# Graph attention: the first batch's projections reordered, its stores and loads interleaved by need, and one load of values moved behind the regrouping

**Profiler page.** One profiled execution on the slowest core, in us unless ns is written; L12 is line 12 of the kernel. 1 busy time (PEld: TensorE's weight loads), 2 busy tenths in 40 slices (PEclk: granted clock), 3 DMA queues, 4 the chain that ended last, 5 costly groups with the idle time before them and its releaser, 6 DMA issues.

```text
span 1170.6 us, 24964 instructions
## 1 busy us (share of the span) xinstructions
PE 1102.6 (94%) x9344; PEld 799.3 (68%) x9344; DVE 981.7 (84%) x1716; ACT 1046.0 (89%) x1876; POOL 431.3 (37%) x359
## 2 busy tenths in 40 slices
PE   6499999999999999999999999999999999999895
PEld 5267777677776777677776777767777777766653
DVE  4389989788988889889888898989899898888873
ACT  3399999999999999989999999999999999998983
POOL 3012344432344442244442334444233444332434
PEclk9599999999999999999999999999999999999998
DMA  9976689967896788967899678886888669974433
GB/s 332 346 208 190 216 277 275 283 177 238 271 310 209 224 253 267 296 209 213 276 297 284 185 221 271 281 280 183 261 259 307 220 175 297 282 204 117 119 83 98
DMA packets 157622, 277.95 MB, mean 237 GB/s; under 512 B 15680, under 2 KB 87872, under 8 KB 157504
## 3 DMA queue, kind: packets, MB, share of 16 engines
q1 hardware_dynamic: 157504, 276.36, 76.2%
HBM read 126.36 MB, written 82.84 MB: 179 GB/s over the span
## 4 chain that ended last, share of the span: by engine, by line
PE 32%; ACT 23%; DVE 21%; SPq 9%; DMA 8%; issue 6%; POOL 0%; DVEq 0%; POOLq 0%; ACTq 0%
ACT neg_logits L714 12%; DVE neg_logits L833 11%; PE attn L592 10%; PE ring L563 9%; ACT probs_T L767 8%; SPq L331 8%; DMA probs_T<-turned_probs 6%; PE score L534 5%; DVE turned_probs L848 5%; DVE probs_T L900 3%; PE ring L611 2%; PE ring L473 2%; PE ring L484 1%; ACT proj_out L696 1%; DMA q_parts<-q_out 1%
## 5 line engine op out<-in xcount | busy, mean ns | idle before, releaser
L833 DVE CUSTOM_DVE_ANT_0 neg_logits<-score,adj_log 128x1024 f32<-128x1024 f32 x512 | 616.1, 1211 | 109.0 <-PE score L534 105.1
L714 ACT ACTIVATE neg_logits<-neg_logits,neg_max 128x1024 f32<-128x1024 f32 x512 | 594.4, 1161 | 48.9 <-DVE neg_max L833 48.0
L563 PE MATMUL ring<-ident,neg_logits 128*128 128x128 f32 x3072 | 450.7, 277 | 8.4 <-ACT probs_T L767 3.0
L563 PEld LDWEIGHTS ring<-ident,neg_logits 128*128 128x128 f32 x3072 | 352.4, 141 | 148.3 <-issue 96.5
L767 ACT COPY probs_T<-ring 128x512 f32<-128x512 f32 x640 | 352.3, 588 | 18.5 <-PE ring L563 17.0
L534 PE MATMUL score<-k_stack,q_early 128*128 128x512 f32 x768 | 264.8, 433 | 34.1 <-DVE neg_max L833 18.8
L592 PE MATMUL attn<-probs_T,v_sb 128*32 128x256 f32 x4096 | 262.2, 385 | 1.0 <-ACT probs_T L767 1.0
L981 POOL COPY inv_wide<-inv_sum 128x256 f32<-128x256 f32 x64 | 25.5, 399 | 562.4 <-DVE inv_sum L855 562.4
L951 POOL TENSOR_SCALAR adj_log<-adj_log 128x1024 f32<-128x1024 f32 x64 | 178.0, 2782 | 148.6 <-DMA adj_log<-adj 148.6
L592 PEld LDWEIGHTS attn<-probs_T,v_sb 128*32 128x32 f32 x4096 | 114.2, 110 | 89.5 <-issue 35.1
L848 DVE STREAM_TRANSPOSE turned_probs<-neg_logits 128x1024 f32<-128x1024 f32 x128 | 158.8, 1241 | 15.1 <-DMA probs_T<-turned_probs 12.0
(11 more groups left out here) (59 smaller groups left out, 833.8 us busy)
## 6 DMA issues: line engine op xcount, KB each, us to landing
probs_T<-turned_probs SPq DMA_DIRECT2D x512, 128.0 KB, 3.8
adj_log<-adj SPq DMA_DIRECT2D x64, 512.0 KB, 5.8
k_stack<-k_parts SPq DMA_DIRECT2D x32, 1024.0 KB, 6.3
k_parts<-proj_out SPq DMA_DIRECT2D x56, 512.0 KB, 5.4
q_parts<-proj_out SPq DMA_DIRECT2D x56, 512.0 KB, 4.5
q_early<-q_parts SPq DMA_DIRECT2D x32, 512.0 KB, 5.0
x_raw<-xT SPq DMA_DIRECT2D x16, 512.0 KB, 5.1
q_early<-q_parts SPq DMA_DIRECT2D x32, 256.0 KB, 4.0
```

The source lines that it names most:

```text
L563: mm = nc.tensor.transpose(bank[:, k * P:(k + 1) * P], neg_logits[j % LSLOTS][:, kt * P:(kt + 1) * P], ident[:])
L714: nc.scalar.activation(neg_logits[j % LSLOTS][:], neg_logits[j % LSLOTS][:], ACT.Exp, bias=neg_max[j % LSLOTS][:], scale=-1.0, accum_out=r ...
L833: nc.vector.tensor_tensor_reduce(neg_logits[j % LSLOTS][:], score[j % 2][:], adj_log[(QT * g + t) % ADJ_SLOTS][:], -1.0, NEVER, ALU.add, A ...
```

**Starting point.**

| What | Value |
| --- | --- |
| median of 3 runs | 1171.52 us (1163.33 to 1172.15) |
| profiled execution, its own time | 1172.36 us |
| its span | 1170.6 us |
| PE (TensorE matmul) busy | 1102.6 us, 94% |
| ACT (ScalarE) busy | 1046.0 us, 89% |
| DVE (VectorE) busy | 981.7 us, 84% |
| POOL (GpSimd) busy | 431.3 us, 37% |
| chain that ended last: PE, ACT, DVE | 32%, 23%, 21% |
| chain that ended last: SyncE's queue, DMA | 9%, 8% |

**Computes.**

```python
q = (x @ Wq.T + bq).reshape(b, n, H, DK).transpose(0, 2, 1, 3)
k = (x @ Wk.T + bk).reshape(b, n, H, DK).transpose(0, 2, 1, 3)
v = (x @ Wv.T + bv).reshape(b, n, H, DK).transpose(0, 2, 1, 3)
logits = jnp.einsum('bhqd,bhkd->bhqk', q, k) / np.sqrt(DK)
logits = logits + jnp.log(jnp.clip(adj, ADJ_MIN, None))[:, None, :, :]
attn = jax.nn.softmax(logits, axis=-1)
out = jnp.einsum('bhqk,bhkd->bhqd', attn, v)
out = out.transpose(0, 2, 1, 3).reshape(b, n, d) @ Wo.T + bo
return _layer_norm(x + out, gamma, beta)
```

**Modification.** The eight query and key projections of batch 0 are made in the order of `FIRST_ORDER`, as (half of the tokens, output), over six banks of PSUM. The second half of x is loaded and split ahead of the query weights. The stores of the first six projections, of the queries only the first pair's tokens, are issued ahead of the loads of keys and queries for the first pair; the stores of all other queries stand behind those loads. The first unit waits for the key stores and the first pair's query stores, unit 12 for the rest. One adjacency load goes behind the stores. In the main loop, the load of quad 1's values at a batch's first pair is issued behind the regrouping instead of before it. The splits of the third weight and of the next x are moved as well.

```diff
 OUTS = 6
 STORES = (0, 2, 4, 5)
+
+FIRST_ORDER = ((0, 1), (1, 1), (0, 3), (0, 0), (1, 0), (0, 2), (1, 3), (1, 2))
+FIRST_VALUES = ((0, 4), (0, 5), (1, 4), (1, 5))
 QT = 2
...
         proj_ready = sem("proj_ready")
         proj_hi_done = sem("proj_hi_done")
         proj_done = sem("proj_done")
-        first_stored = sem("first_stored")
+        first_stored = [sem(f"first_stored{m}") for m in range(DC)]
+        queries_stored = sem("queries_stored")
         stored = [sem(f"stored{s}") for s in range(2)]
         k_loaded = [sem(f"k_loaded_{n}") for n in ("01", "23", "45", "67")]
...
             load_weights(0, wkT)
             load_x(x_raw, 0, 0)
+            load_x(x_raw1, 0, 1)
             load_weights(1, wqT)
             sp.dma_start(bk_col[:], bk).then_inc(biases_in, 16)
             sp.dma_start(bq_col[:], bq).then_inc(biases_in, 16)
             load_weights(2, wvT)
             sp.dma_start(bv_row[:], bv.partition_broadcast(P)).then_inc(biases_in, 16)
-            load_x(x_raw1, 0, 1)
             for row, vec in ((bo_row, bo), (gamma_row, gamma), (beta_row, beta)):
                 sp.dma_start(row[:], vec.partition_broadcast(P)).then_inc(consts_in, 16)
             sp.dma_start(wo[:], woT.rearrange("(c p) n -> p c n", p=P)).then_inc(consts_in, 16)
...
                 return (q_dram[quad * 4 * P:(quad + 1) * 4 * P, g * PAIR:(g + 1) * PAIR]
                         .rearrange("(p h) t -> p h t", h=QH))
-            def load_q_early(g):
-
-                sp.dma_start(q_early[:, QH:EARLY, :].bitcast(F32),
-                             q_rows(1, g)[:, 0:EARLY - QH, :]).then_inc(q_loaded[0], 16)
-                sp.dma_start(q_early[:, 0:QH, :].bitcast(F32), q_rows(0, g)).then_inc(q_loaded[0], 16)
+            def load_q_early(g, quad):
+
+                heads = slice(QH, EARLY) if quad else slice(0, QH)
+                sp.dma_start(q_early[:, heads, :].bitcast(F32),
+                             q_rows(quad, g)[:, 0:heads.stop - heads.start, :]).then_inc(q_loaded[0], 16)
             def load_q_late(g):
...
                     dst = k_store[:, m, :, r, tokens] if o < 2 else q_store[:, m, r, :, tokens]
                     sp.dma_start(dst, parts.bitcast(F32)).then_inc(sem, 16)
-            def store_first(o, src, h, done):
-
-                sp.wait_ge(proj_done, done)
-                for m in range(DC):
-                    store_parts(o, m, slice(h * TOK, (h + 1) * TOK), src[h][:, m], first_stored)
-
-            for n in range(ADJ_SLOTS):
+            def store_first(n, first, last, sem):
+
+                h, o = FIRST_ORDER[n]
+                sp.wait_ge(proj_done, n + 1)
+                store_parts(o, o % DC, slice(h * TOK + first, h * TOK + last),
+                            (k_out if o < 2 else q_out)[h][:, o % DC, :, first:last], sem)
+
+            for n in range(QT):
                 load_adj(n)
             sp.wait_ge(x_lo_ready, 1)
             load_x(x_raw, 1, 0)
-            store_first(0, k_out, 0, 2)
-            store_first(2, q_out, 0, 4)
-            store_first(0, k_out, 1, 6)
-
-            sp.wait_ge(first_stored, 16 * 12)
+            for n, (h, o) in enumerate(FIRST_ORDER[:6]):
+                store_first(n, 0, TOK if o < 2 else PAIR, first_stored[o % DC])
+
+            sp.wait_ge(first_stored[1], 16 * 6)
             load_k(2, 0)
-            load_q_early(0)
+            load_q_early(0, 1)
+            sp.wait_ge(first_stored[0], 16 * 6)
+            load_q_early(0, 0)
             load_k(0, 0)
             load_k(1, 0)
-            store_first(2, q_out, 1, 8)
+            load_q_late(0)
             load_k(3, 0)
-            load_q_late(0)
-            sp.wait_ge(first_stored, 16 * 16)
+
+            store_first(2, PAIR, TOK, queries_stored)
+            store_first(5, PAIR, TOK, queries_stored)
+            store_first(6, 0, TOK, queries_stored)
+            store_first(7, 0, TOK, queries_stored)
+            for n in range(QT, ADJ_SLOTS):
+                load_adj(n)
+            sp.wait_ge(queries_stored, 16 * 8)
             def store_projection(g, b, i, n):
...
                     sp.wait_ge(scores_ready, UNITS * g + 6)
                     load_k(0, b + 1)
-                if i == 0 and has_prev:
-
-                    sp.wait_ge(pv_done, QUADS * g)
-                    load_v(1, b)
                 if last_of_batch and has_next:
                     sp.wait_ge(scores_ready, UNITS * g + 10)
                     load_k(2, b + 1)
...
                 if has_next:
                     sp.wait_ge(scores_ready, UNITS * g + QUAD_LAST[0] + 1)
-                    load_q_early(g + 1)
+                    load_q_early(g + 1, 1)
+                    load_q_early(g + 1, 0)
                 regroup(g, 0)
                 regroup(g, 1)
                 if 2 * g + 3 < QT * PAIRS:
...
                     load_adj(2 * g + 3)
                 regroup(g, 2)
                 regroup(g, 3)
+                if i == 0 and has_prev:
+
+                    sp.wait_ge(pv_done, QUADS * g)
+                    load_v(1, b)
                 if last_of_batch and has_next:
                     load_k(1, b + 1)
                 if projecting:
...
             first_x = ((x_hi, x_lo), (x_hi1, x_lo1))
-            for h in range(HALVES):
-                pe.wait_ge(x_hi_ready, h + 1)
-                pe.wait_ge(x_lo_ready, h + 1)
-                for o in range(4):
-                    if h == 0:
-
-                        pe.wait_ge(w_hi_ready, o // 2 + 1)
-                        pe.wait_ge(w_lo_ready, o // 2 + 1)
-                    else:
-
-                        pe.wait_ge(proj_done, o + 1)
-                    channel_projection(proj[:, o, :], *first_x[h], o)
+            for n, (h, o) in enumerate(FIRST_ORDER):
+                if n < HALVES:
+                    pe.wait_ge(x_hi_ready, h + 1)
+                    pe.wait_ge(x_lo_ready, h + 1)
+
+                pe.wait_ge(w_hi_ready, o // 2 + 1)
+                pe.wait_ge(w_lo_ready, o // 2 + 1)
+                if n >= OUTS:
+
+                    pe.wait_ge(proj_done, n - OUTS + 1)
+                channel_projection(proj[:, n % OUTS, :], *first_x[h], o)
             pe.wait_ge(w_hi_ready, 3)
             pe.wait_ge(w_lo_ready, 3)
-            for h in range(HALVES):
-                for o in (4, 5):
-                    if h == 1:
-
-                        pe.wait_ge(proj_done, 8 + o - 3)
-                    value_projection(proj[:, o, :], *first_x[h], o)
+            for v, (h, o) in enumerate(FIRST_VALUES):
+                n = len(FIRST_ORDER) + v
+
+                pe.wait_ge(proj_done, n - OUTS + 1)
+                value_projection(proj[:, n % OUTS, :], *first_x[h], o)
             pe.wait_ge(proj_done, OUTS * HALVES)
...
             split_weights(0)
             split_x(x_raw, 0, 0)
+            split_x(x_raw1, 0, 1)
             split_weights(1)
-            split_weights(2)
             act.wait_ge(biases_in, 16 * 3)
             act.wait_ge(bias_scaled, 1)
-
-            split_x(x_raw1, 0, 1)
             def high_part(dst, bank, ready, o):
...
                                      bias=(bk_col if o < 2 else bqs_col)[:, o % DC:o % DC + 1]).then_inc(proj_hi_done, 1)
-            for h in range(HALVES):
-                for o in range(4):
-                    high_part((k_out if o < 2 else q_out)[h][:, o % DC, 0, :], proj[:, o, :], 4 * h + o + 1, o)
+            for n, (h, o) in enumerate(FIRST_ORDER):
+                if n == 2:
+                    split_weights(2)
+                high_part((k_out if o < 2 else q_out)[h][:, o % DC, 0, :], proj[:, n % OUTS, :], n + 1, o)
             def log_adjacency(g, t):
...
                         head, t = unit(j)
                         if j == 0 and not has_prev:
-                            act.wait_ge(first_stored, 16 * 16)
+                            for m in range(DC):
+                                act.wait_ge(first_stored[m], 16 * 6)
+                        if j == QUAD_FIRST[1] and not has_prev:
+
+                            act.wait_ge(queries_stored, 16 * 8)
                         if j in QUAD_FIRST and has_prev:
                             act.wait_ge(pv_done, QUADS * g + QUAD_FIRST.index(j) - 1)
...
             split_weights(0)
             split_x(x_raw, 0, 0)
+            split_x(x_raw1, 0, 1)
             split_weights(1)
-            split_weights(2)
             dve.wait_ge(biases_in, 16 * 3)
             nc.vector.tensor_scalar(bqs_col[:], bq_col[:], SCALE, None, ALU.mult).then_inc(bias_scaled, 1)
             dve.wait_ge(bias_scaled, 1)
-            split_x(x_raw1, 0, 1)
-
-            def low_part(dst, hi, bank, n, o):
-
-                dve.wait_ge(proj_hi_done, 4 * n + o + 1)
+            def low_part(dst, hi, bank, done, o):
+
+                dve.wait_ge(proj_hi_done, done)
                 nc.vector.scalar_tensor_tensor(dst, bank, (bk_col if o < 2 else bqs_col)[:, o % DC:o % DC + 1],
```

(27 more changed lines are left out.)

**After the run.** Faster: a run takes 1.2% less time than it did.

The changed kernel takes 1154.86 us (median of 4 runs, 1150.36 to 1156.49) and the kernel before 1170.76 us beside it: 15.9 us less, a ratio of 0.9878 with a 95% interval of 0.9849 to 0.9907.

A forecast was written before the change was run, and what follows sets the result against it. Transfers were taken to bound the prologue, TensorE, ScalarE and VectorE together the rest. From 1171.5 us, 14 us for the beginning and 8 us for the batch starts gave 1149.5 us, predicted as 1150 us, range 1139 to 1160 us.

The forecast's parts named there:

- The first unit at 38 us: Beginning: with only all keys and the first pair's queries stored first, the first unit writes near 38 us, 14 us less.
- 31 us for the transfers ahead of the first unit: Beginning: 4 MB keys, 1 MB queries, 3.5 MB inputs, 1.75 MB first loads make 10.25 MB, 31 us at 333 GB/s.
- The term of 7 us: Beginning: two waits from a store to its load and the first score, logits and exponential add some 7 us.
- The other transfers hide behind the first pair: First pair: the other stores and loads, 6.5 MB or 20 us, hide behind this pair, which takes over 30 us.
- the whole 14 us of the first unit: Beginning: the first unit writes near 38 us instead of 52.2 us, and all 14 us come off the kernel's time.
- 1.1 us at each of seven batch starts, 8 us: Seven later batch starts: quad 1's load moved behind the late regrouping saves 1.1 of 1.44 us each, 8 us in all.
- The way to the other side: Postponed query transfers delay the first pair's projections and regrouping; regrouping stays late behind key stores: 1167 us; within 1%: 0.12.
- 1.6 us as the least for the values' load: Batch starts: the load of quad 1's values, 0.5 MB, takes at least 1.6 us at 333 GB/s.

**Why the prediction was right, and where it missed.**

Forecast were 1150 us, 21.5 us less, in a range from 1139 to 1160 us. Measured were 1154.86 us, 15.9 us less. Both mechanisms were right, the wait for all stores in the beginning and the late regrouping at the batch starts, and the beginning was sized too large.

**The main cause.** The kernel became faster because transfers that nobody needs yet no longer stand ahead of those that engines wait for, in two places. In the beginning, the first unit of attention used to wait until all query stores had landed, at 52.2 us. Now it waits for the keys and the first pair's queries, which the new order stores and loads first, and starts at 42.51 us. Both parts are needed. With everything changed but this one condition, it started at 53.41 us and the kernel took 1163.09 us, in one run. The condition relaxed in the old order was not run; it could have brought at most 3.0 us, since in the old kernel VectorE came free for the first unit only at 49.2 us. At the batch starts, the load of quad 1's values (0.5 MB) went ahead of the regrouping of the probabilities. With only this load moved in the old kernel, the first pairs of batches 1 to 6 fell from 35.2-36.3 us to 34.5-35.2 us and the kernel took 0.9949 of its time. With only the beginning changed it took 0.9933.

**The first unit at 38 us: too early by 4.5 us.** The forecast added 31 us for the transfers ahead of the first unit (10.25 MB at 333 GB/s) and some 7 us for two waits and the first score, logits and exponential. The mis-sized term is the volume. The forecast counted it in units of 2^20 bytes and the rate in units of 10^9, so that 10.25 MB are 10.7 million bytes; and 11.8 million had moved when the first score began, at 36.33 us, so that this term took 36.3 us and not 31. The sum had left out the next batch's x (0.5 MB), issued ahead of the stores. The remaining 0.6 million bytes belong to what was issued behind the first pair's queries, the keys of the next heads first of all; the trace does not tell these apart. That the rate came out (326 GB/s) is partly luck: the 333 GB/s were read over a stretch of the old kernel with a sag to 211 GB/s in it, and the new stretch begins with 5 us at 171 GB/s.

The term of 7 us came out near, at 6.2 us from the first score to the first unit's transposition, but for another reason. The transfers ran on through the waits for stores (340 GB/s from 30 to 35 us), so these added little of their own. The first unit's exponential was done at 40.2 us, but VectorE turns the first unit only after the logits of two more, and the second unit's score, which waited for its keys, began at 38.96 us. That cost 2.3 us, up to 42.51 us. In a program order with units made ahead, the first result needs the inputs of all units ahead of it.

**The other transfers hide behind the first pair: not all, and neither does other work.** The forecast took the whole 14 us of the first unit as a gain at the end. Of the 9.71 us by which the first unit came earlier, 1.85 us were given back within the first pair (32.44 to 34.29 us).

Of these, 1.3 us were lost at once: VectorE's second transposition came 6.5 us after the first, and before the change 5.2 us. In the old kernel the wait was not empty. Three units' exponentials, and the six matrix products of the first projection for the next batch (from 49.36 us on), were made in it. Now this projection stands in the pair's chain, 2.25 us at a granted clock of 0.62 (a mean over both levels) where the same six products take 1.40 us at the full clock. VectorE idles 0.93 us for the projection's eviction by ScalarE and 0.20 us for the logarithm behind it; it idled for neither before.

The other 0.56 us were lost at the end of the pair, where VectorE waited for the regrouping.

The net gain is what the second pair's start shows: 84.66 to 76.80 us, 7.9 us, not 14. The other profiles bear this out: it was 77.75 and 78.67 us in two more runs with the new beginning, and 85.80 and 86.66 us in the two in which the first unit waited for all stores. What is gained at a wait must be read behind the place where the pipeline is full again.

**1.1 us at each of seven batch starts, 8 us: right for six of them.** The regrouping was to land earlier with the load of quad 1's values behind it. Six of the seven gained 7.35 us in all, 1.2 us each; with the 7.9 us of the beginning that is close to the measured 15.9 us. The seventh, where the last batch starts, did not gain (33.56 and 33.74 us). That the load is the cost, and not that SyncE's queue stood still for it, was shown by keeping the wait in its old place and moving the load alone: five of six first pairs stayed at 34.5 us. The Trainium skill, "DMA: Bandwidth & Descriptors", section "Queues, rings and completion order", says that each DMA engine consumes a queue's descriptors in ring order. The runs agree: what was issued ahead of the regrouping made it land late, and VectorE's waits for it fell from 12.0 to 4.0 us when the load alone was issued behind it.

**The way to the other side came only in small.** That the postponed stores would hold up the first pair's regrouping and projections, for 1167 us, was the forecast's strongest objection. The landing of the first pair's regrouping is indeed on the chain now, from 72.72 us for 3.96 us. VectorE waited 0.56 us for it at the second pair's start, and 1.36 and 1.55 us in the two other profiles with the new beginning; in the kernel before it did not wait there.

**What to carry to other kernels.**

Where one queue carries all transfers, look for each landing on the chain at what was issued ahead of it and isn't needed yet; moving half a megabyte behind a pair's last needed transfer gave back 1.2 us each time here. Split a wait for "all is stored" into what the first reader or overwriter needs and the rest: putting that one condition back cost 8.2 us here (1163.09 us in one run against 1154.86 us). Then issue first what that reader needs: in the old order the split wait could have brought at most 3.0 us. Price such a change by everything that stands ahead in program order, and by the start of the next full stage, because work that was done inside the old wait comes back.

**What the runs showed of the hardware.**

The DMA engines' busy share says little of the rate. Windows of the kernel after, in the beginning and during a regrouping:

```profile
15.00:20.00 5.00, 5.00 (x23) 4.07 (x22) 3.41 (x5) 2.76 (x5) 4.79 (x2) 1.00 1.05 408
...
340.00:343.00 3.00, 2.92 (x34) 1.87 (x35) 3.00 (x9) 3.00 (x7) 0.40 (x1) 1.00 0.99 213
```

At nearly the same share (1.05 and 0.99) the engines moved 408 GB/s with stores of 256 and 512 KB, and 213 GB/s while 128 KB regroupings were under way. So a least time worked out from a volume depends on the stretch that the rate is read from. The forecast gave 1.6 us as the least for the values' load, worked out with 333 GB/s; in the kernel before, that load was issued at 342.12 us, ahead of the regrouping, and 325 GB/s moved in the 3 us from 344 us on. The first pairs gained less than those 1.6 us, 1.2 us each.
